# More unused products of TensorE in the gaps and bank waits of a four-block attention kernel

## What was changed

The order of the work and the banks stay as they are. Three things in the plan differ. The share of recent activity up to which gaps from 0.15 us on are filled rises from 0.55 to 0.7. In the first stretch, which now lasts to 8.0 us of the model and not 7.0, a gap gets `int(gap / FILLER / 2 + 0.5)` products, and no longer 0.85 of what is left after 0.1 us. And where TensorE waits in the model over 0.15 us for a bank that is still being read, at recent activity under 0.7, products for 0.6 of that wait are put ahead of the job.

```diff
-ACTIVE = 0.55
+ACTIVE = 0.7
+
+PADDED = 0.6
-COLD_UNTIL = 7.0
+
+COLD_UNTIL = 8.0
...
-        del ready[(j, i)]
+        there = ready.pop((j, i))
...
                 if gap > (FILLED_FROM if sum(r[1] for r in recent) > ACTIVE * STRETCH else FILLED_IF_IDLE):
-                    n = int(max(1.0, FILLED_SHARE * (gap - 0.1) / FILLER / (2 if start < COLD_UNTIL else 1)))
+                    n = int(gap / FILLER / 2 + 0.5) if start < COLD_UNTIL else int(max(1.0, FILLED_SHARE * (gap - 0.1) / FILLER))
                     fillers[j] = n, PAIRED[0] if early else unit
                     recent.append((start, n * FILLER))
+                elif start - clock[e] > FILLED_IF_IDLE and free[unit] >= there \
+                        and sum(r[1] for r in recent) < ACTIVE * STRETCH:
+                    fillers[j] = int(max(1.0, PADDED * (start - clock[e]) / FILLER)), unit
+                    recent.append((start, fillers[j][0] * FILLER))
```

## The computation

```python
# block 0: 16 heads of width 8, keys are the tokens (causal) and the context together
scores = einsum('bthd,bshd->bhts', q, concat([k_self, k_ctx])) / sqrt(dh)
x = x + einsum('bhts,bshd->bthd', softmax(where(mask, scores, -inf)), concat([v_self, v_ctx]))
x = x + gelu(ln(ln(x)) @ w1) @ w2
# block 1: 16 heads of width 8
x = attention(ln(x), ln(x)) @ Wo1 + x          # 512 keys
x = attention(ln(x), context) @ Wo2 + x        # 154 keys
lin, g = split(ln(x) @ Wff1, 2)
x = (lin * (g * sigmoid(1.702 * g))) @ Wff2 + x
# block 2: one head of width 128, over the tokens and then over the context, then two gelu layers
# block 3: one head of width 128, keys are the context; out + x
```

## Where the time went without the edit

| | before |
|---|---|
| time, median of 3 runs | 270.19 us (269.73 to 270.39) |
| profiled execution | 270.65 us |
| its span, slowest core | 268.8 us |
| spans of all cores | 265.8 to 268.8 us |
| mean granted TensorE clock of the cores | 0.967 to 0.981 |
| TensorE (PE) busy | 253.8 us (94%), 2386 matmuls |
| of these, unused products (L1120) | 169, 28.2 us busy, mean 302 ns |
| VectorE (DVE) busy | 186.5 us (69%) |
| ScalarE (ACT) busy | 162.6 us (60%) |
| GpSimd (POOL) busy | 65.3 us (24%) |
| chain that ended last | PE 83%, DVE 7%, issue 3%, ACT 3% |

### Its profile

How to read it: one execution, slowest core, us unless ns; L and a number is a source line. 1 busy time by engine, 2 the same in 40 slices (tenths; PEclk the granted TensorE clock), 3 DMA queues, 4 the chain that set the end, 5 groups by cost and what they waited for, 6 DMA issues and landing times.

```text
span 268.8 us, 6907 instructions; the slowest of 8 cores (265.8 to 268.8 us)
## 1 busy us (share of the span) xinstructions
PE 253.8 (94%) x2386; PEld 159.6 (59%) x2386; DVE 186.5 (69%) x523; ACT 162.6 (60%) x297; POOL 65.3 (24%) x182
## 2 busy tenths in 40 slices
PE   5999999999999998999899999999999999999986
PEld 2676676555565655665445444555455578867763
DVE  6468888889972489387589989836667455547652
ACT  3463666565668842656986768686767755441342
POOL 3166244102220204041133122102412311014220
PEclk9979999999999996699999999999999999999999
DMA  5592070000000110000210000400000000000000
GB/s 131 137 285 113 12 223 6 2 2 0 4 2 2 35 38 0 0 4 1 70 50 2 0 2 2 117 5 0 2 4 0 2 0 2 0 4 1 2 0 20
DMA packets 9895, 8.64 MB, mean 32 GB/s; under 512 B 2189, under 2 KB 9479, under 8 KB 9735
## 3 DMA queue, kind: packets, MB, share of 16 engines
q1 hardware_dynamic: 9239, 7.66, 10.0%
q10 hardware_dynamic: 624, 0.54, 0.7%
HBM read 6.26 MB, written 1.94 MB: 31 GB/s over the span
## 4 chain that ended last, share of the span: by engine, by line
PE 83%; DVE 7%; issue 3%; ACT 3%; POOL 1%; DMA 1%; ACTq 0%; DVEq 0%; POOLq 0%
PE psum L1020 13%; PE psum L990 12%; PE psum L953 7%; PE psum L917 6%; PE psum L1120 5%; PE psum L1041 4%; PE psum L1016 3%; PE psum L945 3%; PE psum L869 3%; PE psum L1160 3%; PE psum L1058 3%; PE psum L969 3%; PE psum L949 2%; DVE mx L1520 2%; PE psum L884 2%
## 5 line engine op out<-in xcount | busy, mean ns | idle before, releaser
L1520 DVE TENSOR_REDUCE mx<-psum 128x2 f32<-128x308 f32 (+5 forms) x176 | 95.0, 583 | 20.6 <-PE psum L945 7.4
L1354 ACT ACTIVATE E<-psum 128x1024 f32<-128x1024 f32 (+1 forms) x72 | 70.2, 976 | 33.6 <-PE psum L990 24.7
L990 PE MATMUL psum<-q_stack,k_stack 100*128 100x256 bf16 (+1 forms) x224 | 35.9, 271 | 0.0
L1020 PE MATMUL psum<-E,v_self 128*9 128x256 f32 (+1 forms) x448 | 33.5, 366 | 0.0
L953 PE MATMUL psum<-k_stack,q_stack 100*128 100x512 bf16 (+3 forms) x96 | 29.4, 332 | 0.9 <-DVE tm L1680 0.4
L1120 PE MATMUL psum<-identb 128*128 128x256 bf16 x169 | 28.2, 302 | 2.0 <-POOL nhalf L1851 2.0
L1807 POOL TENSOR_TENSOR rs<-mv,nhalf 128x1 f32<-128x1 f32 x34 | 18.9, 557 | 39.3 <-DVE mv L1480 39.0
L1825 POOL TENSOR_SCALAR nm<-mx 128x8 bf16<-128x8 f32 x28 | 6.8, 244 | 86.2 <-DVE mx L1520 62.8
L990 PEld LDWEIGHTS psum<-q_stack,k_stack 100*128 100x128 bf16 x224 | 21.1, 100 | 7.0 <-issue 2.3
L1120 PEld LDWEIGHTS psum<-identb 128*128 128x128 bf16 x169 | 18.2, 110 | 6.0 <-POOL nhalf L1851 1.9
L917 PE MATMUL psum<-parts,late 32*128 32x256 bf16 (+1 forms) x168 | 19.6, 289 | 0.9 <-ACT q_stack L1323 0.4
(11 more groups left out here) (218 smaller groups left out, 448.0 us busy)
## 6 DMA issues: line engine op xcount, KB each, us to landing
wset<-in_weights SPq DMA_DIRECT2D x1, 1664.0 KB, 15.3
q_stack<-q_scratch SPq DMA_DIRECT2D x6, 192.0 KB, 3.2
bc<-in_bc SPq DMA_DIRECT2D x1, 960.0 KB, 10.3
wset<-in_weights SPq DMA_DIRECT2D x1, 832.0 KB, 8.0
q_scratch<-parts SPq DMA_DIRECT2D x3, 192.0 KB, 2.0
q_scratch<-parts SPq DMA_DIRECT2D x3, 128.0 KB, 2.2
k_stack<-k_scratch SPq DMA_DIRECT2D x2, 192.0 KB, 3.2
x<-in_x SPq DMA_DIRECT2D x2, 128.0 KB, 3.8
```

The costliest lines, as they stand in the source:

```text
L990: mm = pe.matmul(ps[:, j * HT:j * HT + HT - q0], k, q, start=True, stop=not masked)
L1020: mm = pe.matmul(o, v, e[:, j, 0:HT - q0], start=first, stop=last, tile_position=(0, KB * j), skip_group_check=True)
L1354: r = act.activation(e[:, :, 0:m], ps.rearrange("p (j t) -> p j t", j=4)[:, :, 0:m], ACT.Exp)
L1520: dve.tensor_reduce(o, src, AX.X, ALU.max).then_inc(frees(job), 1)
```

## Forecast, written ahead of the run

The prediction took TensorE, at its clock's pace, as the limit, with loads and ScalarE also bounding the start: 270.2 - 1.7 - 0.8 + 1.2 = 268.9 us, put at 268.3 us for other drops, range 265.0 to 271.2 us.

## On the chip

New time over old: 0.9978, so close to no change.

| | before | after |
|---|---|---|
| time, median of 12 runs each | 270.18 us | 269.44 us (269.19 to 269.83) |
| ratio, 95% interval | | 0.9978 (0.9970 to 0.9985) |
| profiled execution | 270.65 us | 269.67 us |
| its span, slowest core | 268.8 us | 267.9 us |
| spans of all cores | 265.8 to 268.8 us | 265.2 to 267.9 us |

The kernel became faster by 0.22%. One of the twelve runs before took 288.22 us, in a slower state that any kernel can fall into, and is left out of the ratio. The order of every engine and all banks are the same; 37 products were added. From the plans: 6 in the first 9 us, 4 at 18 to 24 us, 6 in or just ahead of the waits near 98 us, 9 near 130 us (131 to 140 us on core 4), the other 12 spread over the rest, one or two at a time.

A forecast was written before the change was run, and what follows sets the result against it.

The forecast's parts named there:

- within 0.3%: Whole kernel: the time stays within 0.3% of the kernel before; chance 0.19, beside 0.57 for faster and 0.24 for slower.
- Step 1: Clock drop at 94 to 128 us: products in bank waits shorten the stretch at the lower clock, saving 1.7 us.
- the prediction's upper bound: Clock drop at 94 to 128 us: if gone altogether, at most 5.1 us of 10.3 us would come back.
- Step 2: Start of the kernel: filling every early gap brings TensorE to full speed earlier, saving 0.8 us.
- Step 3: Bank waits: added products follow the bank's claim and delay real matmuls; some ten at 0.12 us each cost 1.2 us.
- Step 4: Other clock drops, at 13 to 21 us: they may shrink too, moving the forecast from 268.9 to 268.3 us.
- The strongest case for the other side: Whole kernel: drops stay where they are and some 15 products on the path cost 1.8 us, giving 272.0 us.

## Review

### Why the prediction held in direction and missed in size

The prediction was 268.3 us, 1.9 us less than before; 269.44 us was measured, 0.6 to 0.7 us less. The sign held and the time lies in the stated range. The forecast gain was about three times the measured one, and 0.22% lies in the case "within 0.3%", to which the prediction gave a chance of 0.19.

**The main cause of the measured outcome.** Six products in the first 9 us save 1.6 us, and the products put into bank waits give 0.9 us back. With the new rule of the first stretch alone the kernel took 268.42 us (ratio 0.9942, 0.9930 to 0.9954). With everything but that rule it took 270.83 us (1.0033, 1.0020 to 1.0045). With everything but the rule for bank waits it took 268.71 us (0.9946, 0.9934 to 0.9959).

**Step 1: a shorter clock drop near 100 us gives 1.7 us. This step failed.** The stretch was read rightly: the granted clock falls to its lower level, 1.2 GHz, for 10.2 us on six of eight cores and for 6.8 us on two, after TensorE had waited for banks. After the change it was again six and two, and on the slowest core the stretch took 29.2 us in place of 29.5 us. What failed was that a gain on some cores was booked as a gain of the kernel. The products spare the drop on some cores, in some executions. Without the six products near 98 us, 11% of all core spans lay below 266 us and none below 264.5 us; with them, 42% and 30%, and the mean span was 266.0 us in place of 266.9 us. Yet the slowest of eight cores took 267.7 us without and 267.65 us with them. In 12 of 12 executions after, the slowest core had a mean clock of 0.965 to 0.974, while the cores below 266 us had 0.984 to 0.998. Among eight cores, at least one missed the gain every time.

The price of the drop was overrated too. Where four cores of one execution kept the upper clock and three fell for 10.2 us, the stretch took 25.5 us against 28.6 to 29.2 us: 3.1 to 3.7 us, where the prediction's upper bound was 5.1 us. That VectorE and the waits for it do not slow down is the likely reason; no run separates it. A drop that was only shortened, from 10.2 to 6.8 us, gave back 0.2 to 0.9 us, so to shorten it is worth little.

**Step 2: full pace earlier in the first stretch gives 0.8 us. The mechanism held and the term was half of what was measured, 1.6 us.** In the kernel before, two fp32 matmuls of 256 columns took 1.22 us at 8.67 us on core 4, and 0.70 us at 8.56 us after. Full pace, read from the lengths of known matmuls, came at about 10 to 14 us on seven of eight cores before, and at 5.3 to 8.3 us on all cores after. With only the first stretch new, the 37th of ScalarE's 297 instructions started at 35.3 us in the mean of the cores and no longer at 36.8 us. The prediction held that loads and ScalarE bound this stretch. They did so less than that: ScalarE's third activation of the projections started at 9.34 us and no longer at 9.94 us, ahead of which it had been idle for 0.52 us, waiting for the slow matmul. The Trainium skill (TensorE: Matmul & The Clock Gate, Part 1: The HAM clock gate) says that "the default state is throttled, and activity releases the throttle". The trace agrees: the first long run of products, nine in 2.10 us, went at 0.23 us each, and later ones, such as seven in 0.93 us, at 0.13 us.

The 13 early products of the kernel before were worth nothing: without them it took the same time (1.0007, 0.9993 to 1.0020). On seven of eight cores the pace rose no earlier for them. The gain of the change comes from the six that were added to them; they raise the number and shorten the gaps at once, and which of the two decides was not separated.

**Step 3: ten products on the path cost 1.2 us. The mechanism held, and the term measured 0.9 us.** From the 121st to the 133rd instruction of ScalarE every core took 10.00 us with nine products in the waits there. Without products there it took 9.48 us, on all eight cores before and on the two cores that kept the upper clock when these nine alone were left out. From the 133rd to the 289th, the slowest core took 124.34 us without the rule for bank waits and 124.66 us with it: 0.52 + 0.32 = 0.84 us. The price of one product was overrated: nine cost 0.52 us, 0.06 us each and not 0.12 us, since the waits at that place shrank by 0.07 to 0.09 us each. But the rule for bank waits added 21 products, not ten. They are on the path because the function claims the bank of the real job before it issues them: the wait for VectorE stays (0.64 us without, 0.57 us with three products), and the real matmul then starts 0.34 us after the bank is free.

**Step 4: 0.6 us more, since other drops may shrink. It did not show.** At 13 to 21 us six of eight cores of the profiled execution after still fell, for 3.4 to 6.8 us; before it was five. The sum with measured terms is -1.6 + 0.9 + 0.0 = -0.7 us, against 0.6 to 0.7 us measured.

**The strongest case for the other side** was 272.0 us: no drop moved, and 15 products on the path at 1.8 us. Half of it came true for the part without the first stretch, which is 0.9 us slower than before.

**What stays open.** Why one core falls and another does not was not settled. Without the nine products near 130 us, which cost 0.5 us on every core, the kernel took 269.39 us (268.78 to 271.05), and six of eight cores of its profiled execution fell near 130 us, which cost each 1.1 to 1.5 us. With the new first stretch alone, no core fell there, though TensorE had the same waits. Those cores had all fallen near 100 us. But without the nine products one core fell near 98 us and again near 130 us, and without the rule for bank waits one fell near 101 us and again near 132 us.

### What to carry to other kernels

Unused matmuls paid here ahead of the first heavy work, once there were enough of them and the gaps were short: 13 bought nothing, 19 bought 1.6 us. They cost time where they stand between a bank that has just come free and the job that waits for it. A product for such a wait would have to go into another bank, ahead of the claim; that was not tried. In a program whose time is that of the slowest of eight cores, a measure that spares a clock drop only on some cores is to be booked at next to nothing, and the spans and clocks of all cores over several executions show it at once.

### What the runs showed that was not expected

- The profile's clock column reads 1.00 in the first 6.7 us of the kernel before, while its products take 0.24 us each (1.67/7) and later ones 0.13 us (0.93/7, after). The first entry of the clock record comes only at 7 to 14 us before, and at 5.3 to 8.2 us after, and that is where the pace doubles; ahead of it the column shows full speed for want of an entry. The pace of one known matmul tells the state there.
- Thirteen products in the first 9 us changed the time by nothing measurable, and six more beside them by 1.6 us.
- A drop of 6.8 us near 100 us cost a core nearly as much as one of 10.2 us: 28.3 to 28.4 us for the stretch against 28.6 to 29.2 us, and, in the kernel with all but the new rule of the first stretch, 25.5 us with no drop.
- With one program in one execution, cores at the same work kept the upper clock near 100 us or lost it for 10.2 us.
- With nine products near 130 us taken out, the clock fell there on six of eight cores, on five of which it had not fallen near 100 us.
